# VectorE's order in the first layer of a two-layer graph network: the ranking's product moved behind run maximum, difference and slots

## Chip, cores and metric

One of the cores of a Trainium2 chip runs the whole kernel. The metric is device time of one execution in microseconds (us). Each kernel is timed several times; what is shown is a median.

## What is computed

100000 nodes with 128 features each, 12500 drawn edges, taken in both directions, and a loop edge for each node. Two layers, each a layer norm, a rectifier and a graph layer whose result is added to its input:

```
edge_index = jnp.stack([src, dst])
h = jnp.maximum(_layernorm(x, axis=-1), 0.0)
x = x + _L0_gnn_ref(h, edge_index, ...)
h = jnp.maximum(_layernorm(x, axis=-1), 0.0)
x = x + _L1_gnn_ref(h, src, dst, ...)
```

The first graph layer, on which the change bears, makes a message for each edge by a small two-layer network of `concat(x_col, x_row - x_col)` and keeps, for each node, the maximum over its incoming edges (`segment_max`). The second takes means over incoming and outgoing edges and passes them through a gated recurrent cell.

## The kernel before

Nodes are worked in 261 groups of 384 (three tiles of 128 rows, one row a partition). After a preparation that sorts edges into lists for each group, the first layer is one software-pipelined loop over the groups, in which every engine has its own list of stages; then the second layer is another such loop.

`fixed_loop` writes the loop for one engine. Each entry of its list is a pair of a lag and a stage: in turn n the engine runs, in the written order, each stage for group n minus its lag. An engine's instructions go in that order; engines wait for each other by counting semaphores (`after`, `landed`). A third number in an entry lets a stage run longer or shorter than the groups: NEXT is 5, and REST is 248 - 261, so that the ranking's stages run for 248 columns. 24 turns are written out ahead, then 4 passes of a loop of 56 turns, then the rest.

In VectorE's list of the first layer:

- `add_x` (L2382) adds the layer's result in PSUM to the input rows; `statistics1` (L2389) takes row statistics of the sum, for the second layer's norm.
- `scales` (L2354) and `shifts` (L2358) turn deviations into the factors of the norm.
- `members` (L2305) compares a column of list numbers with 262 group numbers: the ranking's member rows.
- `one_hot` (L2376) makes the matrix that spreads edge results over the group's rows.
- `read_ranks` (L2317), the ranking's product, multiplies the member rows with the ranking sums in PSUM bank `mp_r` and adds along the row, which gives each entry's rank. It is printed as two instructions, the product and the reading of its accumulator.
- `statistics` (L2334) takes row statistics of input rows (three instructions) and of rows gathered for edges (two).
- `run_maximum` (L2365) scans the messages in PSUM for the running maximum; `gains` (L2371) is its difference to a second part of them.
- `entries` (L2311) copies four turns' entries, in one turn out of four; `slots` (L2324) turns a rank into a row number for GpSimd's scatter.
- `averages` (L2344) joins statistics of eight columns, both norms at once.

TensorE's list: `turn_rows` (L2237) with lag 5, `results` (L2262 to L2268) 7, `counts` (L2229) 2, `ranks` (L2224) 1, `messages` (L2251) 6, `mlp` (L2244 to L2246) 5, `turn_gains` (L2256) 6. The product waits for `ranks` of its own column, `counts` for the product, `run_maximum` for `messages`, `turn_gains` for the difference.

ScalarE's list: `deviation` (L2175) waits for the averages, `gains_turned` (L2198) stands next and makes the gain rows for `results`, then the hidden layer, the columns, the first norm (L2182) and the second (L2205). GpSimd's list: two gathers of edge rows (L2135), one row of the norm (L2144), the scatter of entries to the lists (L2152), which waits for slots, and the q add (L2160), which waits for the second norm. SP loads rows and lists, and the resets, which wait for a run maximum.

Of the kernel before, what the change touches and what calls it, by code (L numbers as in the profile page):

```python
# [89 lines left out]
def fixed_loop(eng, total, stages, span=UN):  # L90


    stages = [(at[0], at[1], at[2] if len(at) > 2 else 0) for at in stages]
    turns = (total - PEEL * UN) // span
    rest = total - PEEL * UN - turns * span
    for n in range(PEEL * UN):
        for lag, stage, _ in stages:
            if n >= lag:
                stage(Step(0, n - lag, span))
    if turns > 0:  # L100
        with eng.Fori(0, turns) as i:
            for n in range(PEEL * UN, PEEL * UN + span):
                for lag, stage, _ in stages:
                    stage(Step(i, n - lag, span))
    for n in range(rest + max(lag + more for lag, _, more in stages)):
        for lag, stage, more in stages:
            if n - lag < rest + more:
                stage(Step(turns, PEEL * UN + n - lag, span))
# [1847 lines left out]
def layer_max_sorted(nc, env):  # L1956
# [8 lines left out]
    REST = COLUMNS_OUT - G  # L1965
# [7 lines left out]
    with ExitStack() as ctx:  # L1973
# [301 lines left out]
        def _(v):  # L2275
            V = nc.vector
            other = v.value_load(unfit_i[0:1, 0:1], min_val=0, max_val=1)
            with v.If(other < 1):
# [106 lines left out]
                def statistics1(st):  # L2385
                    after(v, "x1", st)
                    after(v, "mv", st, per=COLUMNS, back=2 - NEXT)
                    for q in range(3):
                        V.bn_stats(stats[:, st.slot(2, -NEXT), 5 + q, :], x1s[:, st.slot(4), q * D:(q + 1) * D]).then_inc(S["bn1"], 1)  # L2389

                fixed_loop(v, G, [(8, add_x), (4, scales, NEXT), (4, shifts, NEXT), (8, statistics1), (0, members, REST), (6, one_hot),
                                  (1, read_ranks, REST), (3, statistics), (6, run_maximum), (0, entries, REST), (6, gains), (2, slots, REST),
                                  (3, averages, NEXT)], SPAN)
                v.wait_ge(S["last"], COLUMNS_OUT)
                link(V.tensor_copy(out_n[:, :], ps_r[:, 0:G]))
# [507 lines left out]
```

## Time and profile before

| | |
|---|---|
| median of 3 runs | 3301.29 us (3296.66 to 3303.86) |
| the profiled execution | 3298.16 us |
| its span, first to last instruction | 3296.1 us |
| VectorE (DVE) busy | 2881.4 us, 87% |
| TensorE (PE) busy | 2732.0 us, 83% |
| GpSimd (POOL) busy | 2352.5 us, 71% |
| ScalarE (ACT) busy | 2148.4 us, 65% |
| granted TensorE clock, mean | 0.984 |

The profile is of one execution, and its time differs a little from the median. Shares of the span are means over the preparation (some 150 us), the first layer (to about 1650 us) and the second layer. Idle time of an engine is put down to what released it last.

### The profile page before, as it was taken

To read this page: it belongs to the slowest core of one execution; us is meant where nothing else is said; L and a number is where in the kernel's file an instruction comes from. 1 tells how busy PE (TensorE), PEld (TensorE's weight loads), DVE (VectorE), ACT (ScalarE), POOL (GpSimd) and SP (SyncE) were. 2 spreads that over 40 slices of the span, in tenths; PEclk is the share of its full clock that TensorE was granted. 3 is DMA by queue.
4 is the path that set the end of the run, shared out by engine and by line. 5 is a ranking of instruction groups with operands and counts; after the bars stand their busy time and mean duration, and the time that the engine had idled before them with its cause. 6 is when DMAs were issued, how large, how long until landed. Compare 5 with 4: busy or idle time off the path is not lost. (4 is left out here: it accounts for less than half of the span.)

```text
span 3296.1 us, 83072 instructions
## 1 busy us (share of the span) xinstructions
PE 2732.0 (83%) x17264; PEld 1794.9 (54%) x17264; DVE 2881.4 (87%) x11001; ACT 2148.4 (65%) x4706; POOL 2352.5 (71%) x2636
## 2 busy tenths in 40 slices
PE   1088788778877887878919999999999999999998
PEld 0066666666666666666715555555555555555554
DVE  8788888788878887888838999999999999999998
ACT  0077777777777777777906666666666666666665
POOL 1277777777777777777628777777777777777774
PEclk9999999999999999999959999999999999999999
DMA  0144444444444444444526656656666666565564
GB/s 22 42 119 144 137 144 139 133 138 143 139 135 139 141 141 132 141 138 144 163 58 164 169 168 165 166 164 167 167 167 164 164 166 167 166 166 164 163 168 124
DMA packets 551786, 473.08 MB, mean 144 GB/s; under 512 B 256018, under 2 KB 525089, under 8 KB 551432
## 3 DMA queue, kind: packets, MB, share of 16 engines
q1 hardware_dynamic: 493128, 365.94, 38.4%
q0 software_dynamic: 58304, 103.51, 11.7%
q14 instruction: 265, 2.17, 0.2%
q8 instruction: 89, 1.46, 0.2%
HBM read 313.07 MB, written 156.07 MB: 142 GB/s over the span
## 5 line engine op out<-in xcount | busy, mean ns | idle before, releaser
L2580 POOL DMA_INDIRECT s_rows<-h_dram,s_idx x1044 | 996.2, 954 | 293.1 <-issue 254.9
L2700 PE MATMUL sp_g<-s_wb,s_hT 128*128 128x512 f16 x2349 | 609.1, 379 | 0.0
L2135 POOL DMA_INDIRECT m_xg<-in_x_dram,m_lst x522 | 506.5, 970 | 134.8 <-issue 83.3
L2713 PE MATMUL sp_g<-s_proj,s_onehot 128*128 128x384 f16 x3132 | 594.1, 326 | 0.0
L2713 PEld LDWEIGHTS sp_g<-s_proj,s_onehot 128*128 128x128 f16 x3132 | 306.3, 98 | 172.0
L2688 PE MATMUL sp_p<-s_wq,s_dT 128*128 128x384 f16 x1566 | 344.7, 329 | 44.9 <-DVE s_proj L2823 19.0
L2160 POOL TENSOR_TENSOR m_q_rows<-m_x1s,m_h1s 128x384 f32<-128x384 f32 x261 | 259.6, 995 | 151.1 <-ACT m_h1s L2205 128.7
L2627 ACT ACTIVATE s_ru<-sp_g,s_unscale 128x768 f32<-128x768 f32 x261 | 235.3, 901 | 189.8 <-PE sp_g L2713 189.1
L2205 ACT ACTIVATE m_h1s<-m_x1s,m_nm,m_rs 128x128 f32<-128x128 f32 x783 | 328.0, 488 | 2.0 <-DVE m_nm L2358 2.0
L2182 ACT ACTIVATE m_h<-m_x,m_nm,m_rs 128x128 f32<-128x128 f32 x783 | 328.5, 493 | 0.9 <-DVE m_nm L2358 0.8
L2152 POOL DMA_INDIRECT lists_src<-m_entry,m_slot_i x248 | 256.8, 1036 | 59.3 <-issue 56.6
L2700 PEld LDWEIGHTS sp_g<-s_wb,s_hT 128*128 128x128 f16 x2349 | 208.6, 98 | 158.4 <-issue 0.8
L2175 ACT ACTIVATE m_std<-m_mv,m_eps 128x8 f32<-128x8 f32 x266 | 80.0, 301 | 316.6 <-DVE m_mv L2344 316.6
L2631 ACT ACTIVATE sp_g<-s_pre,s_unscale 128x384 f32<-128x384 f32 x261 | 152.6, 585 | 205.0 <-DVE s_pre L2841 205.0
L2244 PE MATMUL mp_h<-m_hT,m_w1a 128*128 128x512 f32 x522 | 267.6, 594 | 0.5 <-ACT m_hT L2188 0.4
L2616 ACT ACTIVATE s_proj<-sp_p,s_share 127x384 f16<-127x384 f32 x261 | 151.7, 581 | 174.7 <-PE sp_p L2688 174.7
L2588 POOL TENSOR_TENSOR s_diff<-s_rows 128x256 f32<-128x256 f32 x261 | 193.0, 740 | 80.3 <-DVE s_split L2817 71.9
L2688 PEld LDWEIGHTS sp_p<-s_wq,s_dT 128*128 128x128 f16 x1566 | 111.3, 97 | 226.6 <-DVE s_proj L2823 124.6
L2265 PE MATMUL mp_x<-m_w,m_hid 128*128 128x128 f32 x1566 | 218.9, 276 | 0.0
L2268 PE MATMUL mp_x<-m_gain_rows,m_onehot 128*128 128x128 f32 x1566 | 218.6, 276 | 0.0
L2237 PE MATMUL mp_t<-ident_f,m_h 128*128 128x128 f32 x1305 | 194.5, 280 | 20.4 <-issue 14.7
L2265 PEld LDWEIGHTS mp_x<-m_w,m_hid 128*128 128x128 f32 x1566 | 210.8, 192 | 0.1
(283 smaller groups left out, 6699.8 us busy)
## 6 DMA issues: line engine op xcount, KB each, us to landing
m_x<-in_x_dram SPq DMA_DIRECT2D x261, 192.0 KB
h_dram<-m_h1s SPq DMA_DIRECT2D x261, 192.0 KB
q_dram<-m_q_rows SPq DMA_DIRECT2D x261, 192.0 KB
s_h_rows<-h_dram SPq DMA_DIRECT2D x261, 192.0 KB
s_q_rows<-q_dram SPq DMA_DIRECT2D x261, 192.0 KB
out_dram<-s_out_rows SPq DMA_DIRECT2D x261, 192.0 KB
s_erow<-lists_src SPq DMA_DIRECT2D x261, 128.0 KB
m_reset<-resets SPq DMA_DIRECT2D x261, 64.0 KB
```

Source lines behind the costliest of these rows:

```text
L2135: G_.indirect_dma_start(out=xg[:, st.slot(4), q, :], out_offset=None, in_=x[:, :], in_offset=bass.IndirectOffsetOnAxis(ap=lst[:, st.slot(U ...
L2152: G_.indirect_dma_start(out=out_lists[:, :], out_offset=bass.IndirectOffsetOnAxis(ap=slot_i[:, st.slot(4), 0:1], axis=0), in_=entry[:, st. ...
L2160: G_.tensor_tensor(q_rows[:, st.slot(4), :], x1s[:, st.slot(4), :], h1s[:, st.slot(4), :], ALU.add).then_inc(S["q"], 1)
L2182: A.activation(h[:, st.slot(2), q, :], rows, ACT.Identity, bias=nm[:, st.slot(4), q:q + 1], scale=rs[:, st.slot(4), q:q + 1]).then_inc(S[" ...
L2205: A.activation(h1s[:, st.slot(4), q * D:(q + 1) * D], x1s[:, st.slot(4), q * D:(q + 1) * D], ACT.Relu, bias=nm[:, st.slot(4, -NEXT), 5 + q ...
L2244: T.matmul(ps_h[:, 0:4 * P], w1a[:, :], hT[:, s2, 0:4 * P], start=True, stop=True)
L2265: T.matmul(ps_x[:, q * D:(q + 1) * D], hid[:, st.slot(4), q * P:(q + 1) * P], w2[:, :], start=False, stop=False, skip_group_check=True)
L2580: G_.indirect_dma_start(out=rows[:, s4, q, :], out_offset=None, in_=h1_dram[0:G * GROUP, :], in_offset=bass.IndirectOffsetOnAxis(ap=idx[:, ...
L2627: A.activation(ru[:, st.slot(2), :, :], ps_g[st.slot(2)][:, :, 0:2 * D], ACT.Sigmoid, scale=unscale[:, :]).then_inc(S["ru"], 1)
L2688: mm = T.matmul(ps_p[:, 0:H3], dT[:, s2, (2 * k + of) * P:(2 * k + of + 1) * P], wq[:, w, k, :], start=(q == 0), stop=(q == 2))
L2700: T.matmul(bank[:, t, :], hT[:, st.slot(4), of, t * P:(t + 1) * P], wb[:, w, :], start=(q == 0), stop=False, skip_group_check=True)
L2713: mm = T.matmul(ps_g[s2][:, t, 0:H3], onehot[:, st.slot(4), k, t * P:(t + 1) * P], proj[:, s2, k, w, :], start=False, stop=(k == 1 and w = ...
```

## The change

Only VectorE's list of the first layer changes. The product leaves its place behind the one-hot and goes behind the slots, ahead of the averages. Run maximum, difference and slots keep their order among each other; the copy of entries now stands behind the slots.

```
@@ -2389,7 +2389,7 @@
                 fixed_loop(v, G, [(8, add_x), (4, scales, NEXT), (4, shifts, NEXT), (8, statistics1), (0, members, REST), (6, one_hot),
-                                  (1, read_ranks, REST), (3, statistics), (6, run_maximum), (0, entries, REST), (6, gains), (2, slots, REST),
+                                  (3, statistics), (6, run_maximum), (6, gains), (2, slots, REST), (0, entries, REST), (1, read_ranks, REST),
                                   (3, averages, NEXT)], SPAN)
```

VectorE's order in one turn before, from the averages of the turn before it (ISA is the product and the reading of its accumulator, `m_picked` and `m_rank` what they write):

```order
L2305 TENSOR_SCALAR m_in_group<-m_iota_g,out_group 128x262
L2376 TENSOR_SCALAR m_onehot<-m_iota_loc,m_lst 128x384
L2317 ISA m_picked,m_rank<-m_in_group,mp_r 128x261
L2317 ISA m_rank 128x1
L2334 BN_STATS m_stats<-m_x 128x6 x3
L2334 BN_STATS m_stats<-m_xg 128x6 x2
L2365 SCALAR_TENSOR_TENSOR m_runmax<-m_reset,mp_m 128x128
L2371 TENSOR_TENSOR m_gain<-m_runmax,mp_m 128x128
L2324 TENSOR_SCALAR m_slot_i<-m_rank,out_place 128x1
L2344 BN_AGGR m_mv<-m_stats 128x2 x8
```

The same turn now:

```order
L2305 TENSOR_SCALAR m_in_group<-m_iota_g,out_group 128x262
L2376 TENSOR_SCALAR m_onehot<-m_iota_loc,m_lst 128x384
L2334 BN_STATS m_stats<-m_x 128x6 x3
L2334 BN_STATS m_stats<-m_xg 128x6 x2
L2365 SCALAR_TENSOR_TENSOR m_runmax<-m_reset,mp_m 128x128
L2371 TENSOR_TENSOR m_gain<-m_runmax,mp_m 128x128
L2324 TENSOR_SCALAR m_slot_i<-m_rank,out_place 128x1
L2317 ISA m_picked,m_rank<-m_in_group,mp_r 128x261
L2317 ISA m_rank 128x1
L2344 BN_AGGR m_mv<-m_stats 128x2 x8
```

The two instructions of L2317 moved down past five statistics, the run maximum, the difference and the slots; nothing else moved in this turn.

TensorE's order in one turn, the same before and now, from the results on (`mp_x`) to the turned gains (`mp_g`); `mp_r` is what the product reads, `mp_m` what the run maximum reads:

```order
L2262 MATMUL mp_x<-m_b_wide,m_ones_p 128x384
L2265 MATMUL mp_x<-m_w,m_hid 128x128 x3
L2268 MATMUL mp_x<-m_gain_rows,m_onehot 128x128 x3
L2229 MATMUL mp_r<-m_in_group,not_before 128x261
L2049 REGISTER_ALU
L2224 MATMUL mp_r<-m_in_group,before 128x261
L2251 MATMUL mp_m<-m_hid,m_w 128x256
L2244 MATMUL mp_h<-m_hT,m_w1a 128x512
L2245 MATMUL mp_h<-m_hT,m_w1d 128x128
L2246 MATMUL mp_h<-m_hT,m_w1b 128x128
L2256 MATMUL mp_g<-ident_f,m_gain 128x128
```

Nothing moved here: the ranking's sum (L2224) stands directly ahead of the message product (L2251).

## Rows read from the trace of the kernel before

**Rows 1.** Busy time of each engine in two stretches: first layer, second layer (x: instructions).
```profile
200.00:1500.00 1300.00, 1033.72 (x6544) 809.24 (x6543) 1109.37 (x5929) 998.34 (x2483) 1000.34 (x1129) 0.99 0.46 139
...
1700.00:3296.00 1596.00, 1519.52 (x9665) 847.76 (x9665) 1474.73 (x3958) 990.72 (x1829) 1189.62 (x1306) 0.99 0.60 162
```

**Rows 2.** Groups of VectorE's instructions by line, first layer, 100 to 1650 us.
```profile
L2376 DVE TENSOR_SCALAR m_onehot<-m_iota_loc,m_lst 128x384 f32<-128x384 f16 x261 | 135.5, 519 | 2.0 <-issue 2.0
...
L2317 DVE CUSTOM_DVE_ANT_0 m_picked<-m_in_group,mp_r 128x261 f32<-128x261 bf16 x248 | 106.1, 428 | 100.6 <-PE mp_r L2224 96.9 <-issue 1.4
...
L2305 DVE TENSOR_SCALAR m_in_group<-m_iota_g,out_group 128x262 bf16<-128x262 f16 x248 | 75.6, 305 | 0.0
```

**Rows 3.** Waits of three engines, 400 to 1400 us (total, times, longest).
```profile
ACT m_std L2175 <- DVE m_mv L2344: 223.1, 173, 3.0
...
PE mp_x L2262 <- ACT m_gain_rows L2198: 91.6, 167, 0.9
...
POOL m_q_rows L2160 <- ACT m_h1s L2205: 92.9, 155, 1.5
```

**Rows 4.** One turn in order of time: the loop through VectorE, ScalarE, TensorE.
```profile
809.06 0.64 DVE L2344 BATCH_NORM_AGGREGATE m_mv<-m_stats 128x2 f32<-128x6 f32 x8
...
809.73 0.30 ACT L2175 ACTIVATE m_std<-m_mv,m_eps 128x8 f32<-128x8 f32 x1 [1.22 <-DVE m_mv L2344]
...
809.94 0.26 ACT L2198 ACTIVATE m_gain_rows<-mp_g 128x128 f32<-128x128 f32 x1
...
810.28 0.32 PE L2262 MATMUL mp_x<-m_b_wide,m_ones_p 96*128 96x384 bf16 x1 [0.52 <-ACT m_gain_rows L2198]
...
811.22 0.28 DVE L2305 TENSOR_SCALAR m_in_group<-m_iota_g,out_group 128x262 bf16<-128x262 f16 x1
...
811.40 0.41 DVE L2376 TENSOR_SCALAR m_onehot<-m_iota_loc,m_lst 128x384 f32<-128x384 f16 x1
...
811.89 0.28 PE L2224 MATMUL mp_r<-m_in_group,before 128*128 128x261 bf16 x1
...
812.01 0.59 PE L2251 MATMUL mp_m<-m_hid,m_w 128*128 128x256 f32 x2
...
812.36 0.43 DVE L2317 CUSTOM_DVE_ANT_0 m_picked<-m_in_group,mp_r 128x261 f32<-128x261 bf16 x1 [0.54 <-PE mp_r L2224]
...
812.72 0.68 DVE L2334 BATCH_NORM_STATS2 m_stats<-m_x 128x6 f32<-128x128 f32 x3
...
813.31 0.47 DVE L2334 BATCH_NORM_STATS2 m_stats<-m_xg 128x6 f32<-128x128 f32 x2
...
813.69 0.40 DVE L2365 TENSOR_TENSOR_SCAN m_runmax<-m_reset,mp_m 128x128 f32<-128x128 f32 x1
...
814.69 0.64 DVE L2344 BATCH_NORM_AGGREGATE m_mv<-m_stats 128x2 f32<-128x6 f32 x8
```

**Rows 5.** The same turn in order of time: GpSimd's q add, gathers and scatter.
```profile
808.69 0.99 POOL L2160 TENSOR_TENSOR m_q_rows<-m_x1s,m_h1s 128x384 f32<-128x384 f32 x1 [0.64 <-ACT m_h1s L2205]
...
809.83 0.99 POOL L2135 DMA_INDIRECT m_xg<-in_x_dram,m_lst  x1
...
811.13 0.95 POOL L2135 DMA_INDIRECT m_xg<-in_x_dram,m_lst  x1 [0.30 <-issue]
...
812.74 1.04 POOL L2152 DMA_INDIRECT lists_src<-m_entry,m_slot_i  x1 [0.17 <-issue]
...
814.24 1.00 POOL L2160 TENSOR_TENSOR m_q_rows<-m_x1s,m_h1s 128x384 f32<-128x384 f32 x1 [0.46 <-ACT m_h1s L2205]
```

**Rows 6.** The turn before it: a gather, a stretched one-hot, and the product.
```profile
805.41 0.94 POOL L2135 DMA_INDIRECT m_xg<-in_x_dram,m_lst  x1 [0.30 <-DVE m_nm L2358]
...
805.77 0.76 DVE L2376 TENSOR_SCALAR m_onehot<-m_iota_loc,m_lst 128x384 f32<-128x384 f16 x1
...
806.73 0.43 DVE L2317 CUSTOM_DVE_ANT_0 m_picked<-m_in_group,mp_r 128x261 f32<-128x261 bf16 x1 [0.19 <-PE mp_r L2224]
```

**Rows 7.** DMA issues: the preparation's gathers, the last number us to landing.
```profile
p_pieces<-in_runs,p_run_at POOLq DMA_INDIRECT x6, 3.2
```

More of the change, by code:

```diff
@@ L2391, in _ @@
                 fixed_loop(v, G, [(8, add_x), (4, scales, NEXT), (4, shifts, NEXT), (8, statistics1), (0, members, REST), (6, one_hot),
-                                  (1, read_ranks, REST), (3, statistics), (6, run_maximum), (0, entries, REST), (6, gains), (2, slots, REST),
+                                  (3, statistics), (6, run_maximum), (6, gains), (2, slots, REST), (0, entries, REST), (1, read_ranks, REST),
                                   (3, averages, NEXT)], SPAN)
```

## The prediction

> **What bounds the kernel now.** I read the busy time by stretch first, then the groups of VectorE's instructions, then the waits, and last one turn of the loop in order of time. In the first stretch of [rows 1], inside the first layer, no engine is full: of 1300 us VectorE works 1109.37, TensorE 1033.72, GpSimd 1000.34, ScalarE 998.34. So a chain that runs through several engines must set the pace. The second stretch is the second layer, 1596 us that the change does not enter.
>
> The groups show where VectorE stands: the ranking's product (L2317) was 100.6 us idle in front of its 248 instructions, 96.9 of it for TensorE's ranking sum (L2224) [rows 2]. That is 0.39 us a turn. The other engines wait too [rows 3]: in 1000 us ScalarE waits 223.1 us for the averages (L2344), TensorE 91.6 for the gain rows (L2198), GpSimd 92.9 for the second layer norm (L2205).
>
> One turn shows the loop [rows 4]. It is 5.63 us from one averages to the next (809.06 to 814.69). The averages release the deviation (809.73), behind which, on ScalarE's queue, the turned gains stand (809.94); they release TensorE's results (810.28), behind which the ranking's sum stands (811.89), which ends at 812.17. 0.19 later, at 812.36, the product begins, and everything after it on VectorE stood behind it: statistics 812.72 and 813.31, run maximum 813.69, averages 814.69. It is a closed loop, and VectorE's 0.54 us wait in it is paid by all. Neighbouring turns have the same 5.63 with a wait of 0.19 [rows 6]: there the one-hot (L2376) took 0.76 us and not 0.41, and the wait swallowed it. So the length of a turn is TensorE's answer plus VectorE's work behind the product.
>
> **The change part by part.** It adds and removes no instruction. The product goes behind the slots, ahead of the averages; the run maximum, its difference and the slots go in front of it and of one entries copy in four turns. No DMA moves on SP's or GpSimd's queue.
>
> (a) *The wait at the product.* VectorE arrives at the product's new place after the run maximum, and that needs the message product (L2251), which TensorE issues behind the ranking's sum. So whenever the run maximum has been released, the ranking is there, and the product's wait is gone: -96.9 us [rows 2].
>
> (b) *What is late next: the message.* It ends at 812.01 + 0.59 = 812.60 [rows 4]; with the same 0.19 to be seen, the run maximum could begin at 812.79. In the turn shown VectorE would get there thus: one-hot ends at 811.40 + 0.41 = 811.81, the statistics take 813.69 - 812.72 = 0.97, so 812.78. A tie: the wait is 0.01. With a stretched one-hot VectorE arrives 0.35 later and doesn't wait. From the run maximum to the averages it is 814.69 - 813.69 = 1.00, and now the product beside it: 0.36 if the next instruction overlaps its end as the statistics do (812.36 to 812.72), 0.43 if it does not. The new turn is 812.79 + 1.00 + 0.36 to 0.43 - 809.06 = 5.09 to 5.16. VectorE alone, 5.63 - 0.54, gives 5.09. The overlap's cost lies between 0 and 0.07 x 248 = 17 us; I take +9.
>
> (c) *The stretches.* Today they are hidden in the wait for TensorE; without it they count. Against 0.41 us [rows 4] the one-hots take a mean of 519 ns, and the members 305 against 0.28 [rows 2]: 109 ns x 261 + 25 ns x 248 = 35 us. Since (a) counts the waits that these left over, 35 us more could be gained if they vanish. When they come is in [rows 4 to 6]: with a one-hot that begins 811.40 - 811.13 = 0.27 after the start of GpSimd's second gather it takes 0.41; one at 805.77 - 805.41 = 0.36 is held until 806.53, 0.18 after that gather's end. It is held if it still runs some 0.7 into the gather. GpSimd's turn hangs on ScalarE's second layer norm, so on the averages; a turn that is shorter by 0.4 brings the one-hot 0.4 earlier against that gather, so ahead of it, and into the gap behind the first gather. Then no stretch; but if GpSimd falls behind, it meets the first gather's end instead. Bounds: 0 and -35; a stretch in every turn is a rival below. I take half, -18.
>
> The Trainium skill (SBUF — State Buffer, Who interferes with whom) says that VectorE in a two-port mode and GpSimd share a port pair, which the first holds for its whole instruction while the other is fully blocked. The rows agree only in part: the one-hot of 0.41 us lay wholly inside a gather. By the rule as written members and one-hot would meet one of two gathers in every turn; taken at the row's 0.35 this is the first rival, and the time would be its 3251 instead of 3193.
>
> (d) *GpSimd and the others.* From one q add to the next it is 814.24 - 808.69 = 5.55 with 0.46 of waiting [rows 5], so 5.09 of its own: the same floor again. ScalarE and TensorE have more room: 1.22 us ahead of the deviation, 0.52 ahead of the results [rows 4]. Earlier differences only help TensorE, which waits for them. SP's reset load, which waits for the run maximum, can only go out earlier. The averages keep their place, the turn's last. The slots are earlier, and GpSimd's scatter uses those of the turn before; the rank that it and the second ranking sum need is also read a turn ahead. Cost zero, hidden by that turn.
>
> **Sum**: -97 + 9 - 18 = -106 us. The profiled execution took 3298.16 us (its span 3296.1, 2.1 around it), 0.1% under the median of 3301.29. 3298 - 106 = 3192; a third of the way to the median puts it at **3193**. The floor is a loop of 5.10 us throughout, 0.53 x 248 = 131 us, so 3167. With the waits alone it is 3201.
>
> **The rivals.**
> *Stretched in every turn.* GpSimd's descriptor work meets members or one-hot always, so each turn is as the neighbour of [rows 6]: only 0.19 is left to gain, 0.19 x 248 = 47 us, **3251**. For it: GpSimd has the same floor as VectorE and can slip to where the first gather's end meets members. Against: a longer turn shifts them apart again. Chance 0.12.
>
> *The wait moves to a gather.* The rows of the second gather, issued by 812.08, are read at 813.31 + 5.63 = 818.94, so they may take 6.9 us. These statistics would begin at 811.81 + 0.59 = 812.40 (0.59 is 813.31 - 812.72), so 0.91 earlier in the turn, and the turn is 0.54 shorter: 6.9 - 0.91 - 0.54 = 5.4 us. If landing takes 6.9 nothing is gained, **3298**; at 6.2 half is, 3250. For it: no landing time of these gathers is in the trace. Against: VectorE shows no wait for them, and the indirect gathers of the preparation land in 3.2 us [rows 7]. Chance 0.06.
>
> *The wait does not bind.* If something else sets 5.63 us, TensorE's answer merely comes as early as needed: **3298 to 3301**. For it: turns with and without stretch are equally long. Against: each engine of the loop has a wait every turn, and in the chain each step begins within 0.2 us of the end of the one that releases it. Chance 0.05.
>
> *Slower: the product itself is stretched.* Now it stands directly ahead of the averages, and ScalarE, TensorE and the next turn hang on these. The member rows that it reads lie in SBUF; at its new place GpSimd runs the scatter or the q add. If product, one-hot and members were each held 0.35, a turn is 5.09 + 1.05 = 6.14, 0.51 x 248 = 126 us longer: **3424**. It decides from 0.54 us of stretch a turn. For it: the one-hot shows 0.35. Against: the product has a mean of 428 ns [rows 2], its unhindered 0.43, although the scatter (812.74) and it overlap already [rows 4, 5]. Chance 0.05.
>
> **How the numbers follow.** The forecast has 0.72 and reaches from 3167 (floor) to about 3220 (waits gone, each turn 0.08 lost to ties and stretches). With the first rival this is 0.84, so the range ends at 3252. A measurement of this kernel can tell about 0.2% (6.6 us). Faster: 0.72 + 0.12 + half of the gather rival, 0.87. Same: the other half and the wait that doesn't bind, 0.08. Slower: 0.05.
>
> **What would show it.** Right: no idle time for L2224 at L2317; turns of 5.1 to 5.3 us; ScalarE's wait for the averages shorter by 0.4 to 0.5 a turn; GpSimd's wait for L2205 nearly gone; a small or no wait of the run maximum (L2365) for L2251. (c) is right if the one-hot's mean falls under 470 ns, and wrong if it rises. Wrong altogether: waits of the statistics for a DMA, a product over 0.43 us, or a turn that stays at 5.6 us.

## The result, and the profile after

The changed kernel takes 3177.92 us (3177.8 to 3179.78, 3 runs) against 3301.29: a ratio of 0.963, 95% interval 0.9608 to 0.9652. The forecast was 3193, between 3167 and 3252. The profiled execution took 3177.8 us with a span of 3175.7, so 120.4 us left the span.

Groups of VectorE's instructions in the first layer, after the change (columns as in [rows 2]: busy us in total and mean ns of one, then idle us ahead of them and what ended it):

```profile
L2344 DVE BATCH_NORM_AGGREGATE m_mv<-m_stats 128x2 f32<-128x6 f32 x2128 | 172.3, 153 | 5.3 <-issue 4.7 <-DVE m_stats L2389 0.3
...
L2376 DVE TENSOR_SCALAR m_onehot<-m_iota_loc,m_lst 128x384 f32<-128x384 f16 x261 | 130.3, 499 | 2.6 <-issue 2.6
L2317 DVE CUSTOM_DVE_ANT_0 m_picked<-m_in_group,mp_r 128x261 f32<-128x261 bf16 x248 | 105.9, 427 | 2.3 <-PE mp_r L2224 0.9 <-DVE m_slot_i L2324 0.3
L2365 DVE TENSOR_TENSOR_SCAN m_runmax<-m_reset,mp_m 128x128 f32<-128x128 f32 x261 | 104.2, 399 | 6.1 <-PE mp_m L2251 3.5 <-issue 2.6
L2305 DVE TENSOR_SCALAR m_in_group<-m_iota_g,out_group 128x262 bf16<-128x262 f16 x248 | 77.4, 312 | 0.0
...
L2358 DVE SCALAR_TENSOR_TENSOR m_nm<-m_mv,m_rs 128x8 f32<-128x8 f32 x266 | 63.5, 239 | 9.2
```

The idle time ahead of the product fell from the 100.6 us of [rows 2] to 2.3 (the part for L2224 from 96.9 to 0.9), and the run maximum waits 3.5 us for its message: the wait did not move to another place. One-hots and members take in the mean nearly what they took in [rows 2] (499 and 312 ns, 519 and 305 before). Two rows of the kernel before, not among those shown there, belong beside the first and the last:

```profile
L2344 DVE BATCH_NORM_AGGREGATE m_mv<-m_stats 128x2 f32<-128x6 f32 x2120 | 171.8, 153 | 34.0 <-issue 4.6 <-DVE m_stats L2389 0.2
...
L2358 DVE SCALAR_TENSOR_TENSOR m_nm<-m_mv,m_rs 128x8 f32<-128x8 f32 x264 | 50.0, 190 | 9.1
```

Another 28.7 us of idle time, ahead of the averages, is gone as well, and the shifts (L2358) have grown from 190 to 239 ns.

Waits of the three other engines after the change, 400 to 1400 us (total, times, longest):

```profile
ACT m_std L2175 <- DVE m_mv L2344: 147.5, 190, 3.7
...
PE mp_x L2262 <- ACT m_gain_rows L2198: 149.4, 182, 1.4
...
POOL m_q_rows L2160 <- ACT m_h1s L2205: 5.3, 5, 1.3
```

Beside [rows 3], ScalarE's wait fell from 223.1 to 147.5 us; TensorE's wait for the gain rows rose from 91.6 to 149.4, while its wait for the difference, 99.0 us before, is down to 2.8, so it waits less in all. GpSimd's wait for the second norm fell from 92.9 to 5.3: it has stopped waiting for ScalarE. That is the row to look at.

One turn after the change in order of time, with GpSimd's instructions in it (L2144 is its one row of the first norm):

```profile
802.07 0.64 DVE L2344 BATCH_NORM_AGGREGATE m_mv<-m_stats 128x2 f32<-128x6 f32 x8
...
802.74 0.30 ACT L2175 ACTIVATE m_std<-m_mv,m_eps 128x8 f32<-128x8 f32 x1 [0.64 <-DVE m_mv L2344]
802.75 1.00 POOL L2160 TENSOR_TENSOR m_q_rows<-m_x1s,m_h1s 128x384 f32<-128x384 f32 x1
...
803.53 0.26 DVE L2358 SCALAR_TENSOR_TENSOR m_nm<-m_mv,m_rs 128x8 f32<-128x8 f32 x1
...
803.92 0.99 POOL L2135 DMA_INDIRECT m_xg<-in_x_dram,m_lst  x1 [0.16 <-DVE m_nm L2358]
...
804.58 0.38 DVE L2305 TENSOR_SCALAR m_in_group<-m_iota_g,out_group 128x262 bf16<-128x262 f16 x1
...
804.76 0.41 DVE L2376 TENSOR_SCALAR m_onehot<-m_iota_loc,m_lst 128x384 f32<-128x384 f16 x1
...
804.90 0.28 PE L2224 MATMUL mp_r<-m_in_group,before 128*128 128x261 bf16 x1
...
805.02 0.59 PE L2251 MATMUL mp_m<-m_hid,m_w 128*128 128x256 f32 x2
805.09 0.67 DVE L2334 BATCH_NORM_STATS2 m_stats<-m_x 128x6 f32<-128x128 f32 x3
805.21 0.95 POOL L2135 DMA_INDIRECT m_xg<-in_x_dram,m_lst  x1 [0.30 <-issue]
...
806.07 0.40 DVE L2365 TENSOR_TENSOR_SCAN m_runmax<-m_reset,mp_m 128x128 f32<-128x128 f32 x1
806.21 0.45 POOL L2144 TENSOR_SCALAR m_h<-m_xg,m_rs,m_nm 128x128 f32<-128x128 f32 x1
...
806.83 1.03 POOL L2152 DMA_INDIRECT lists_src<-m_entry,m_slot_i  x1 [0.17 <-issue]
...
806.93 0.43 DVE L2317 CUSTOM_DVE_ANT_0 m_picked<-m_in_group,mp_r 128x261 f32<-128x261 bf16 x1
...
807.32 0.64 DVE L2344 BATCH_NORM_AGGREGATE m_mv<-m_stats 128x2 f32<-128x6 f32 x8
...
807.89 1.01 POOL L2160 TENSOR_TENSOR m_q_rows<-m_x1s,m_h1s 128x384 f32<-128x384 f32 x1
```

The ranking's sum ends at 805.18 and its product starts at 806.93, with no wait. From one q add to the next it is 807.89 - 802.75 = 5.14 us; [rows 5] had 5.55 with 0.46 of waiting. GpSimd loses no time to another engine here: the 0.16 ahead of its first gather is put down to the shifts, but the same gap is 0.16 where issue is named (`e3_slots_early`, at 802.26), and the 0.30 and 0.17 are issue. This turn is the rule: over the first layer 214 of 260 turns, from q add to q add, take between 5.11 and 5.17 us. In the kernel before 13 did, with a median of 5.66.

VectorE's turn is 5.25 in this case. None of its rows shows a wait for another engine, but two of its instructions are longer than they need to be, and both end just behind one of GpSimd's: the shifts take 0.26 us and end at 803.79, 0.04 after the q add; the members take 0.38 and end at 804.96, 0.05 after the first gather. In other turns it is the one-hot that ends 0.18 after the first gather (706.57 and 706.39):

```profile
705.40 0.99 POOL L2135 DMA_INDIRECT m_xg<-in_x_dram,m_lst  x1 [0.16 <-DVE m_nm L2358]
...
705.98 0.59 DVE L2376 TENSOR_SCALAR m_onehot<-m_iota_loc,m_lst 128x384 f32<-128x384 f16 x1
```

### The profile page after: what moved, and what is told of

The parts are those of the page before. It is cut to its first block, busy times and chain, and to the rows that moved or that the text cites. A ratio compares the mean times of both kernels' runs of the same rounds, so it can differ in the third digit from the quotient of the medians.

```text
span 3175.7 us, 83072 instructions
## 1 busy us (share of the span) xinstructions
PE 2679.8 (84%) x17264; PEld 1786.7 (56%) x17264; DVE 2878.5 (91%) x11001; ACT 2149.1 (68%) x4706; POOL 2356.6 (74%) x2636
## 4 chain that ended last, share of the span: by engine, by line
DVE 17%; PE 15%; ACT 11%; issue 7%; ACTq 1%; POOL 0%; DMA 0%; DVEq 0%; SPq 0%; POOLq 0%
PE sp_g L2713 10%; ACT s_ru L2627 7%; DVE s_proj L2823 5%; PE sp_p L2688 5%; DVE s_rh L2835 5%; DVE s_pre L2841 4%; ACT s_proj L2616 4%; ACTq L2493 1%; DVE s_onehot L2811 1%; DVE sp_g L2846 1%; DVE s_junk L2797 1%; PE sp_g L2700 0%; ACT sp_g L2631 0%; DVE s_split L2817 0%; DVE s_hT L2829 0%
## 5 line engine op out<-in xcount | busy, mean ns | idle before, releaser
L2160 POOL TENSOR_TENSOR m_q_rows<-m_x1s,m_h1s 128x384 f32<-128x384 f32 x261 | 262.6, 1006 | 35.8 <-ACT m_h1s L2205 13.8
L2262 PE MATMUL mp_x<-m_b_wide,m_ones_p 96*128 96x384 bf16 x261 | 84.9, 325 | 198.9 <-ACT m_gain_rows L2198 192.4
```

What stands on the lines that cost most here:

```text
L2160: G_.tensor_tensor(q_rows[:, st.slot(4), :], x1s[:, st.slot(4), :], h1s[:, st.slot(4), :], ALU.add).then_inc(S["q"], 1)
```

## The experiments

All times are against runs of the kernel before on the same chip: 3300.87 us for the first four, 3298.68 for the next four, 3300.78 for the last two. Each kernel has five runs; the ratio is given with its 95% interval.

**The wait removed elsewhere.** `e1_ranks_first`, an edit of TensorE's list in the kernel before:

```
-  [(5, turn_rows), (7, results), (2, counts, REST), (1, ranks, REST), (6, messages), ...
+  [(5, turn_rows), (2, counts, REST), (1, ranks, REST), (7, results), (6, messages), ...
```

> The kernel before, with VectorE's order untouched; on TensorE alone the ranking's two sums (counts, ranks) go ahead of the results in each turn. Theory (the gain of the change is the wait of VectorE for the ranking's sum, 96.9 us, and what the sum waits for on TensorE is the results): that wait goes without any move on VectorE, the idle time of 34 us ahead of the averages stays, so about 3298 - 97 = 3200 us (3190 to 3215). Rival 1 (the place in VectorE's order is what counts): no gain, 3290 to 3305. Rival 2 (the wait is all of the gain): as the changed kernel, 3178.

Measured: 3174.64 us, 0.9617 (0.9604 to 0.963). VectorE's order is the old one; two of its groups and GpSimd's q add:

```profile
L2344 DVE BATCH_NORM_AGGREGATE m_mv<-m_stats 128x2 f32<-128x6 f32 x2128 | 172.4, 153 | 33.9 <-issue 4.6 <-DVE m_stats L2389 0.4
...
L2317 DVE CUSTOM_DVE_ANT_0 m_picked<-m_in_group,mp_r 128x261 f32<-128x261 bf16 x248 | 101.9, 411 | 2.0 <-PE mp_r L2224 2.0
```

```profile
L2160 POOL TENSOR_TENSOR m_q_rows<-m_x1s,m_h1s 128x384 f32<-128x384 f32 x261 | 262.6, 1006 | 34.9 <-ACT m_h1s L2205 12.6 <-DVE m_x1s L2382 5.8 <-issue 4.6
```

The wait is gone without any move on VectorE, so the wait was the cost, as the theory has it, and the place in the order was not. But the time is not 3200: it is that of the changed kernel, although the 33.9 us ahead of the averages are all still there. So that idle time is worth nothing in the end, and something else stops the gain at about 3175. GpSimd's row names a candidate: of 1550 us its q add waits 12.6 for the second norm, about what it does in the changed kernel (13.8) and a tenth of the 127.3 of the kernel before.

**The product moved less far.** `e2_after_statistics`, in VectorE's list of the kernel before:

```
-  (1, read_ranks, REST), (3, statistics), (6, run_maximum), ...
+  (3, statistics), (1, read_ranks, REST), (6, run_maximum), ...
```

> The kernel before, with the ranking's product moved only behind the statistics, ahead of the run maximum; the slots stay the last ahead of the averages. Theory (two gains: the wait of 97 us and, apart from it, the idle time ahead of the averages, 34.0 us before and 5.3 after, which is issue time that only the product's new place behind the short slots covers): the wait goes and the idle time stays, 3200 to 3210 us. Rival (the wait is all): 3178, as the changed kernel.

Measured: 3176.83 us, 0.9625 (0.9612 to 0.9638), with 33.7 us ahead of the averages. The rival's number came out, and for a reason that neither had: the same stop.

**The loop shortened, the wait kept.** `e3_slots_early`:

```
-  (1, read_ranks, REST), (3, statistics), (6, run_maximum), (0, entries, REST), (6, gains), (2, slots, REST),
+  (2, slots, REST), (1, read_ranks, REST), (3, statistics), (6, run_maximum), (0, entries, REST), (6, gains),
```

> The kernel before, with only the slots moved, ahead of the product; the averages now come directly behind the difference, 0.29 us, and not behind the slots, 0.21 us. Theory (the idle time of 0.13 us a turn ahead of the averages is issue time behind a short instruction, and it lies in the loop that sets the turn): it shrinks, and the time falls by 10 to 30 us, 3270 to 3290. The wait for the ranking's sum stays at 0.3 to 0.5 us a turn. Rival (that idle time belongs to the averages whatever stands ahead, or to a wait that moves along): no change, 3295 to 3305.

Measured: 3243.1 us, 0.9825 (0.9812 to 0.9839): outside both expectations, and faster than either. Its run maximum and averages in one turn, and the product's group:

```profile
805.96 0.41 DVE L2365 TENSOR_TENSOR_SCAN m_runmax<-m_reset,mp_m 128x128 f32<-128x128 f32 x1
...
806.74 0.64 DVE L2344 BATCH_NORM_AGGREGATE m_mv<-m_stats 128x2 f32<-128x6 f32 x8
```

```profile
L2317 DVE CUSTOM_DVE_ANT_0 m_picked<-m_in_group,mp_r 128x261 f32<-128x261 bf16 x248 | 105.9, 427 | 96.9 <-PE mp_r L2224 93.9 <-DVE m_slot_i L2324 1.9
```

From run maximum to averages it is 0.78 us here and 1.00 in [rows 4]: the slots themselves, not only the gap behind them, have left the part of the turn that lies behind the product. 0.22 x 248 = 55 us; 57.8 were measured. That is what a closed loop does: what is taken out behind the wait counts in full, and what is put ahead of it costs nothing, as the wait takes it up. In the turn of these rows the wait is 0.37 us and not the 0.54 of [rows 4]. That the total hardly changed (96.9 us, 100.6 before) has another reason: VectorE lost less time elsewhere, with one-hots of 431 ns in the mean (519 before) and 15.8 us of idle time ahead of the averages (34.0 before).

**VectorE's idle time covered.** `e4_members_between`, from the changed kernel:

```
-  [(8, add_x), (4, scales, NEXT), (4, shifts, NEXT), (8, statistics1), (0, members, REST), (6, one_hot),
+  [(8, add_x), (0, members, REST), (4, scales, NEXT), (4, shifts, NEXT), (8, statistics1), (6, one_hot),
```

> The changed kernel, with the members moved up between the add of x and the scales, so that VectorE has something to do in the idle time ahead of the scales (46.1 us in the first layer). Theory (VectorE now sets the turn): that idle time goes, 25 to 45 us less than the changed kernel, 3135 to 3155. Rival (GpSimd, whose wait for the second layer norm has fallen to 13.8 us in all, now sets the turn with its own 5.1 us): no gain over the changed kernel, 3170 to 3185, with VectorE's idle time elsewhere.

Measured: 3187.19 us, 0.9656 (0.9643 to 0.9669), 9 us above the changed kernel, with intervals that just overlap; in any case nothing gained. The idle time ahead of the scales did go (46.1 to 6.7 us). The members more than took its place, a mean of 596 ns and not 312, 0.284 x 248 = 70 us, while one-hots and shifts became shorter (410 and 192 ns, 499 and 239 in the changed kernel). GpSimd's turn is the same as there: 201 of 260 lie between 5.11 and 5.17 us. In order of time:

```profile
821.77 1.00 POOL L2160 TENSOR_TENSOR m_q_rows<-m_x1s,m_h1s 128x384 f32<-128x384 f32 x1
...
822.18 0.69 DVE L2305 TENSOR_SCALAR m_in_group<-m_iota_g,out_group 128x262 bf16<-128x262 f16 x1
```

GpSimd's q add ends at 822.77 and the members at 822.87: an instruction of 0.28 us is held to the end of the other engine's.

**One engine lighter at a time.** `e5_vector_light`, from the changed kernel (both row statistics):

```
-  ... x3[:, st.slot(UN), q, :] if q < 3 else xg[:, st.slot(4), q - 3, :]
+  ... x3[:, st.slot(UN), q, 0:D // 2] if q < 3 else xg[:, st.slot(4), q - 3, 0:D // 2]
-  ... x1s[:, st.slot(4), q * D:(q + 1) * D]
+  ... x1s[:, st.slot(4), q * D:q * D + D // 2]
```

> The changed kernel with VectorE lighter and GpSimd untouched: the eight row statistics of a turn read 64 of the 128 columns (this leaves half of the columns out of both norms' statistics), some 0.07 us less each, 0.5 us a turn. Theory (with the wait gone GpSimd's own turn of 5.1 us and more sets the pace, so three different removals of the wait end at the same 3175): no change, 3165 to 3183, VectorE idle by some 0.5 us more a turn. Rival (VectorE's own work sets it): 0.5 x 261 less, 3040 to 3080. If both share it, between the two.

Measured: 3171.99 us, 0.9612 (0.9599 to 0.9625). The interval overlaps that of the changed kernel: half a microsecond a turn taken from VectorE buys nothing that can be told. The idle time that was expected on VectorE did not show up either. Where it went, by the group of the shifts, and one turn in order of time:

```profile
L2358 DVE SCALAR_TENSOR_TENSOR m_nm<-m_mv,m_rs 128x8 f32<-128x8 f32 x266 | 194.1, 730 | 9.2
```

```profile
804.34 1.01 POOL L2160 TENSOR_TENSOR m_q_rows<-m_x1s,m_h1s 128x384 f32<-128x384 f32 x1
804.42 0.96 DVE L2358 SCALAR_TENSOR_TENSOR m_nm<-m_mv,m_rs 128x8 f32<-128x8 f32 x1
```

The shifts, eight elements a row, take 0.96 us: they end at 805.38, the q add at 805.35. No semaphore stands between the two, and VectorE shows no idle time; it waits inside an instruction. GpSimd sets the pace (203 of 260 turns between 5.11 and 5.17 us), and this is how VectorE is made to keep it.

`e6_row_on_scalar` makes GpSimd lighter (ScalarE's first norm does all five rows, the fifth signals `hg`; GpSimd's stage goes):

```
-  for q in range(TILES + 1):      ...  .then_inc(S["h"], 1)
+  for q in range(TILES + 2):      ...  .then_inc(S["h" if q <= TILES else "hg"], 1)
-  fixed_loop(pool, G, [(2, gather), (4, gathered_rows), (3, scatter, REST), (9, carried)], SPAN)
+  fixed_loop(pool, G, [(2, gather), (3, scatter, REST), (9, carried)], SPAN)
```

> The changed kernel with GpSimd lighter and VectorE untouched: GpSimd's one row of the first norm (L2144, 0.45 us a turn and the gap behind it) is done by ScalarE behind its other four. Theory (GpSimd sets the pace): the turn falls until VectorE is the limit; VectorE's one-hots, members and shifts are stretched by 0.17 us a turn in the changed kernel's trace (499, 312 and 239 ns against 410, 280 and 172), so 0.17 x 248 = 42 us or a little more can go, 3120 to 3155. GpSimd's wait for the second norm comes back. Rival (VectorE sets the pace and the stretches stay): 3165 to 3180.

Measured: 3180.21 us, 0.9637 (0.9624 to 0.965): nothing gained. GpSimd waits again in this kernel (200 to 1400 us), but the stretches on VectorE stay:

```profile
POOL m_q_rows L2160 <- ACT m_h1s L2205: 93.2, 160, 3.4
```

```profile
L2376 DVE TENSOR_SCALAR m_onehot<-m_iota_loc,m_lst 128x384 f32<-128x384 f16 x261 | 124.0, 475 | 2.2 <-issue 2.2
```

GpSimd's turn is no longer fixed: 12 of 260 lie between 5.11 and 5.17 us, half of them between 4.83 and 5.30. With GpSimd out of the way VectorE, as it is stretched, needs about the same turn. This run alone does not show it, as ScalarE became heavier by the row: its wait for the averages, 177.3 us in the changed kernel, is 80.2 here (200 to 1400 us). `e8_both_light` below has the same ScalarE and a lighter VectorE and is 32 us faster, so VectorE was a limit here. `e7_row_and_ranks` adds the edit of `e1_ranks_first` to it:

> As the kernel with GpSimd's row on ScalarE, and on TensorE the ranking's two sums ahead of the results, which brings the message product 0.2 us forward. Theory (no VectorE wait for TensorE is left to remove): within 0.3% of that kernel. Rival (once GpSimd is lighter the run maximum's wait for the message is the limit): 10 to 40 us less than it.

Measured: 3177.79 us, 0.9633 (0.9619 to 0.9646), 0.1% from the kernel it was made of: no wait for TensorE is left to take away. `e8_both_light` joins the edits of `e5_vector_light` and `e6_row_on_scalar`:

> The changed kernel with both lighter: row statistics over 64 of 128 columns (half of the columns left out of both norms' statistics) and GpSimd's row on ScalarE. Theory (GpSimd and VectorE are two limits within 0.1 us of each other): now the turn falls by 0.4 to 0.5 us, 3045 to 3080, although neither alone does that. Rival (a third limit, ScalarE or the loop through the averages, lies close under them): 3110 to 3150.

Measured: 3148.45 us, 0.9543 (0.953 to 0.9556). Only both together gain anything, 24 to 32 us beside either alone, so there are two limits, GpSimd and VectorE, and they are equal within 8 us. It is the rival's number, since a third lies close. ScalarE's deviations follow each other in 4.90 us, with no wait on ScalarE between them, and its wait for the averages is down to 44.1 us (200 to 1400 us):

```profile
804.13 0.30 ACT L2175 ACTIVATE m_std<-m_mv,m_eps 128x8 f32<-128x8 f32 x1
...
809.03 0.30 ACT L2175 ACTIVATE m_std<-m_mv,m_eps 128x8 f32<-128x8 f32 x1
```

```profile
ACT m_std L2175 <- DVE m_mv L2344: 44.1, 91, 3.3
```

It waits for the averages in 91 of the 234 turns of that stretch; in the others, as in these rows, ScalarE with its five rows is the limit itself.

**A better version.** `e9_cover_and_row` is `e6_row_on_scalar` with VectorE's idle time covered by an instruction of one input:

```
-  [(8, add_x), (4, scales, NEXT), (4, shifts, NEXT), (8, statistics1), (0, members, REST), (6, one_hot),
+  [(8, add_x), (8, statistics1), (4, scales, NEXT), (4, shifts, NEXT), (0, members, REST), (6, one_hot),
```

> The kernel with GpSimd's row on ScalarE, and on VectorE the statistics of the sum (L2389) moved ahead of the scales, so that they cover the idle time there (37.6 us in 1200 of the first layer) and the shifts move out of the q add, which holds them now. Theory (once GpSimd is lighter, VectorE's own turn is the limit): 20 to 50 us less than that kernel's 3180, so 3130 to 3160, the fastest whole kernel here. Rival (ScalarE with its five rows, or the loop through deviation and results, takes over at once, since the scales come later): 3165 to 3185.

Measured: 3164.51 us, 0.9587 (0.9574 to 0.96), the fastest that computes everything, 15.7 us under `e6_row_on_scalar`, less than expected: of the idle time ahead of the scales (50.2 us, now 5.0) 28.1 us have come back ahead of the statistics, which now follow the sum they read at once.

```profile
L2389 DVE BATCH_NORM_STATS2 m_stats<-m_x1s 128x6 f32<-128x128 f32 x783 | 178.2, 283 | 29.4
...
L2358 DVE SCALAR_TENSOR_TENSOR m_nm<-m_mv,m_rs 128x8 f32<-128x8 f32 x266 | 51.6, 194 | 9.2
```

`e10_cover_only` is the same move without the row on ScalarE:

> The changed kernel with the same move of the statistics of the sum ahead of the scales, GpSimd untouched. Theory (GpSimd's own turn sets the pace): no gain, 3168 to 3183, and VectorE's saved time turns up as longer shifts or other stretched instructions or as waits. Rival (VectorE's idle time ahead of the scales is on the path): 3130 to 3160.

Measured: 3183.93 us, 0.9642 (0.9629 to 0.9655), no gain and, if anything, a little loss: it lies 1 us above the range of the theory. The shifts are held by GpSimd again, 321 ns:

```profile
L2358 DVE SCALAR_TENSOR_TENSOR m_nm<-m_mv,m_rs 128x8 f32<-128x8 f32 x266 | 85.4, 321 | 9.2
```

## Why the prediction was right, and where it was off

*(a), the wait at the product*: forecast -97 us, measured -96.0 for L2224 and -98.3 in all its idle time, and it is the wait that counts, whichever engine's order removes it (`e1_ranks_first`). That the loop is closed is what `e3_slots_early` shows.

*(b), the message*: the tie held, and the run maximum's idle time rose by 3.8 us. The +9 was for the end of the product, which the next instruction might not overlap: from product to averages it is 807.32 - 806.93 = 0.39 us in the turn shown, between 0.36 and 0.43, so 0.03 x 248 = 7 us. Right in kind and size. But from run maximum to averages it is 1.25 us and not 1.36 to 1.43, for a reason that comes below.

*(c), the stretches*: forecast -18, and this term failed. One-hots gave back 5 us (130.3 against 135.5 busy), members cost 2 and the shifts 13: together +10. By its own sign (c) is neither right nor wrong, as the one-hot's mean of 499 ns did not fall under 470 and did not rise. The one-hot did move ahead of the second gather, as forecast, but not into the gap: it met the end of the first gather, the case that the prediction named and gave no price. Of 261 one-hots, counting those over 0.47 us, 75 were held to just behind the end of the second gather before, with a mean of 0.77 us; after, 126 were held to just behind the end of the first, with a mean of 0.58. The shifts were not in the term at all. They meet the q add, which the prediction had not looked at as a holder.

*What the sum left out*: the idle time ahead of the averages, 28.7 us. The prediction kept VectorE's own 5.09 us a turn as a constant, but this idle time depends on which instruction stands there: 34.0, 33.9 and 33.7 us with the slots (before, `e1_ranks_first`, `e2_after_statistics`), 15.8 with the difference (`e3_slots_early`), 5.3 with the product. By VectorE's account the terms are -98 - 29 + 4 + 10 = -113; the span lost 120. That the forecast of -106 lies near both is in part luck: (c) missed by 28 us one way, and this term was missing by 29 the other.

*(d), GpSimd's own turn as the floor*: this is the term that decided, and the prediction used it as an end of its range and not as the likeliest value. It put 3167 on a turn of 5.10 throughout; GpSimd's turn is 5.14. With that the floor is 3298 - (5.63 - 5.14) x 248 = 3176 us, and 3178 was measured. `e1_ranks_first`, `e2_after_statistics` and `e5_vector_light` differ by up to half a microsecond a turn in VectorE's work and idle time and end within 5 us of each other and 6 of the changed kernel; in each more than 200 of 260 turns of GpSimd lie between 5.11 and 5.17 us. So the 28.7 us above are not a cause of the time: without them it would have been the same.

*The rivals.* The stretched turn was real as a mechanism, on the one-hot at the first gather's end in half of the turns, and on others than named (shifts in `e5_vector_light`, members in `e4_members_between`), but it did not cost 0.35 us in each turn of the changed kernel. No statistics of it wait for a gather in the rows read. The product was not held: 427 ns in the mean, 428 before. The rule of the Trainium skill (SBUF — State Buffer, Who interferes with whom), that whoever holds the shared port pair blocks the other for its whole instruction, was said to agree only in part. For the q add the trace agrees with it: shifts and members end 0.03 and 0.10 us behind its end. For the gathers the one-hot of [rows 4] remains, which ran inside one unhindered.

GpSimd's mean turn, 5.18 us, is not far above its usual 5.14. In the changed kernel 13 turns are longer than 5.4 us and add 26 us; 18 of the last 19 are shorter than 4.9 and take off 20. Six of the 13, with 19 of the 26 us, lie 56 turns apart in pairs, where one pass of the loop of 56 turns follows the other. `e4_members_between` has 21 long turns, which add 40 us, and these 14 us more account for its loss of 9.

What stays open: why the other seven turns are long, and what the time would be with ScalarE lighter; no run lightened it.

## What to carry to other kernels

Before pricing a removed wait, add up each engine's own turn without its waits. Where the longest of them lies inside the gain that you expect, the time goes there, and the terms of the sum above it hardly matter. When three different edits end at the same time, look for the engine that has stopped waiting, and lighten one engine at a time; if neither helps alone, lighten both. An instruction that takes several times its usual time is a wait too, though no idle time shows it.

## What was not expected of the hardware

VectorE's shifts and members were held to the end of a GpSimd add that reads SBUF: shifts of 190 ns took 0.96 us, members of 0.28 us took 0.69. Busy shares hide it: in `e5_vector_light` VectorE is busy for 1103.90 of 1200 us, against 1114.38 in the changed kernel, though each turn has half a microsecond less work. And GpSimd set the pace with a busy time of 1094.20 us in 1300, less than VectorE's 1207.88 and ScalarE's 1099.80 (the stretch of the first layer in [rows 1], after the change):

```profile
200.00:1500.00 1300.00, 1084.00 (x7185) 880.86 (x7184) 1207.88 (x6474) 1099.80 (x2734) 1094.20 (x1233) 0.99 0.49 153
```

In the turn shown after the change its five instructions take 1.00 + 0.99 + 0.95 + 0.45 + 1.03 = 4.42 of 5.14 us. Nearly all of the rest are gaps between its own instructions: 0.16 ahead of the first gather, 0.30 ahead of the second, 0.17 ahead of the scatter.
